# Six late blocks of keys and values in place of eight, their context loaded by ScalarE's queue, late parts in other memory

## What was changed

- `EARLY` is 26, so 6 blocks are late, not 8.
- The late jobs beyond the first four are spread evenly over 34 units (`late_before`); before, it was five in every nine units.
- The context of block n + 3 is loaded by ScalarE's queue, when ScalarE takes the first keys of block n; before, by SyncE's queue after the store of block n.
- Late key parts get memory of their own (`k_room`); one of two late context parts moves within `pexp_all`, and one of the two late value areas moves into it. Before the exponentials ScalarE waits only for the stores of the latter.
- Group 0's rows of maxima: the half for e = 0 by SyncE's queue, ahead of the stores of the last two blocks; the half for e = 1 by ScalarE's queue, after its late jobs.
- Group 2's keys and queries are loaded after the last store; before, among the stores.

```diff
-            v_st_late = [sb("v_st_late", [P, H // GH, VC, GH * HV], F32, sc),
-                         vst[1][:, :, :].rearrange("p (g c) f -> p g c f", g=H // GH)]
+            k_room = sb("k_part_late", [P, NKP * 512], F32, sc)
+        pexp = pexp_all[:, :]
+        v_st_late = [pexp[:, 0:H // GH * VC * GH * HV].rearrange("p (g c f) -> p g c f", g=H // GH, c=VC),
+                     vst[1][:, :, :].rearrange("p (g c) f -> p g c f", g=H // GH)]
...
-        c_part_late = [late_parts(room[:, 3072:4096]), late_parts(pexp_all[:, 0:1024])]
-        k_part_late = [pexp_all[:, 1024 + 512 * i:1536 + 512 * i].bitcast(F16).rearrange("p (i n) -> p i n", i=2)
+        c_part_late = [late_parts(room[:, 3072:4096]), late_parts(pexp[:, 2560:3584])]
+        k_part_late = [k_room[:, 512 * i:512 * (i + 1)].bitcast(F16).rearrange("p (i n) -> p i n", i=2)
                        for i in range(NKP)]
...
-        EARLY = (B - 1) * NPB
+        EARLY = B * NPB - 6
...
-        LATE_BESIDE = {0: 1, 1: 1, 2: 1, 3: 1}
-        LATE_PERIOD, LATE_IN_PERIOD = 9, (1, 3, 4, 6, 8)
+        def late_before(unit):
+            return 4 + min(len(LATE_JOBS) - 4, unit * (len(LATE_JOBS) - 4) // (PAIRS + 2))
...
-        def late_before(unit):
-            n = sum(LATE_BESIDE.values()) + sum(i % LATE_PERIOD in LATE_IN_PERIOD for i in range(unit))
-            return min(n, len(LATE_JOBS))
...
@@ SyncE's queue
             one_rows(1)
             load_keys(1, 0)
+            store_projection(EARLY)
+            load_keys(1, 1)
             load_values(0)
-            late(EARLY)
-            load_keys(1, 1)
-            late(EARLY + 1)
+            for n in range(EARLY + 1, EARLY + 4):
+                store_projection(n)
+            sp.wait_ge(s_mxt, 1)
+            max_rows(sp, 0, 0)
+            for n in range(EARLY + 4, len(proj_blocks)):
+                store_projection(n)
             load_keys(2, 0)
-            late(EARLY + 2)
             load_keys(2, 1)
-            late(EARLY + 3)
             load_queries(2)
             one_rows(2)
-            late(EARLY + 4)
-            late(EARLY + 5)
-            sp.wait_ge(s_mxt, 1)
-            max_rows(0)
-            late(EARLY + 6)
-            late(EARLY + 7)
-            context_stored(sp, len(proj_blocks))
+            sp.wait_ge(s_vp, 2 * len(proj_blocks))
             one_rows(3)
...
                 if g >= 1:
                     sp.wait_ge(s_pv, g * CH)
+                else:
+                    context_stored(sp, len(proj_blocks))
                 load_values(g + 1)
@@ ScalarE
                 n, part, i = LATE_JOBS[j]
-                if part == "k" and i == 0 and n + 1 < len(proj_blocks):
-                    ctx_high(n + 1)
+                if part == "k" and i == 0:
+                    if n + 1 < len(proj_blocks):
+                        ctx_high(n + 1)
+                    if n + 3 < len(proj_blocks):
+                        load_block_of_context(act, n + 3)
                 (take_keys if part == "k" else take_values)(2 * n + i, bank[j % 2])
...
             for j in range(4, len(LATE_JOBS)):
+                if j == late_before(PAIRS + 3):
+                    act.wait_ge(s_mxt, 1)
+                    max_rows(act, 0, 1)
                 late_taken(j)
-            context_stored(act, len(proj_blocks))
+            if late_before(PAIRS + 3) == len(LATE_JOBS):
+                act.wait_ge(s_mxt, 1)
+                max_rows(act, 0, 1)
+            act.wait_ge(s_vst[0], 64 * 8)
```

More of the change, by code:

```diff
@@ L747, in head_rows, with max_rows, load_block_of_context @@
             return slice(HALF * e, HALF * e + n)
+        def max_rows(eng, g, e):
+            at = HALF * e + X_MAX
+            for b in range(P // 32):
+                dst = qs[g % NBK][at:at + 3, :, :].rearrange("i p (t b n) -> i (p t) b n", t=2, n=32)[:, :, b, :]
+                eng.dma_start(dst, prt_rows[32 * b + 12 * e:32 * b + 12 * e + 12, :]).then_inc(s_mrow, 16)
+        def load_block_of_context(eng, n):
+            b, c = proj_blocks[n]
+            if n >= 3:
+                eng.wait_ge(s_clo, n - 2)
+            eng.dma_start(cT_of(n), a["ctxT"][b].rearrange("(k p) n -> p k n", p=P)[:, :, c * 512:(c + 1) * 512])\
+                .then_inc(s_cT[n % 3], 16)
         def context_stored(eng, blocks=EARLY):
@@ L824, in store_projection @@
                         sp.dma_start(v_scr[b * 4 + g, :, cb:cb + VC, :], v_st_of(vb)[:, g]).then_inc(s_vst[vb % 2], 16)
[L826 to L831, removed]
             for n in range(EARLY):
-                load_block_of_context(n)
+                load_block_of_context(sp, n)
                 if n >= 3:
@@ L918, in load_values @@
                 sp.dma_start(vst[g % 2][:, :, :], v_scr[g]).then_inc(s_vl[g % 2], 16)
[L920 to L925, removed]
             def one_rows(i):
@@ L934, in _ @@
             sp.wait_ge(s_xz, 32)
-            load_block_of_context(EARLY)
+            load_block_of_context(sp, EARLY)
             load_keys(0, 0)
@@ L938, in _ @@
             one_rows(0)
-            load_block_of_context(EARLY + 1)
-            load_block_of_context(EARLY + 2)
+            load_block_of_context(sp, EARLY + 1)
+            load_block_of_context(sp, EARLY + 2)
             sp.wait_ge(s_init4, NBK)
@@ L988, in _ @@
                     sp.wait_ge(s_pv, g * CH)
+                else:
+                    context_stored(sp, len(proj_blocks))
                 load_values(g + 1)
                 sp.wait_ge(s_mxt, g + 2)
-                max_rows(g + 1)
+                for e in range(2):
+                    max_rows(sp, g + 1, e)
             def self_io(sa, scr):
```

## What the kernel has to compute

```python
B, S, S2, D, H, HD = 4, 256, 4096, 256, 16, 16
x = x + L0_xattn(layernorm(x), ctx_1024, ctx_1024)
x = x + L0_attn(layernorm(x))
x = x + L0_ffn(layernorm(x))                 # routed and shared experts
# the second layer's cross-attention
Q = (layernorm(x) @ Wq + bq).reshape(B, S, H, HD)
KV = (ctx_1024 @ Wkv + bkv).reshape(B, S2, 2, H, HD)
attn = softmax(where(key_padding_mask, -inf, Q @ K.T * HD ** -0.5))
x = x + (attn @ V) @ Wo + bo
x = x + L1_attn(layernorm(x)) ...            # and the last layer's rest
```

## Baseline

| what | value |
|---|---|
| median of 3 executions | 1890.63 us (1886.94 to 1893.21) |
| the profiled execution's own time | 1882.98 us |
| its span in the profile | 1881.2 us |
| mean granted TensorE clock | 0.934 of full speed |
| TensorE busy / VectorE / ScalarE / GpSimd | 1638.9 / 1347.8 / 1095.7 / 276.7 us |
| chain that ended last, by engine | PE 43%, DVE 40%, POOL 4%, issue 4%, DMA 3%, ACT 3% |
| largest line of the chain | the first pass's reduction, L2357, 27% |
| L2357: count, mean | 512, 1214 ns |

### One profiled run, no edit

How to read it: one execution, slowest core, us unless ns; L and a number is a source line. 1 busy time by engine, 2 the same in 40 slices (tenths; PEclk the granted TensorE clock), 3 DMA queues, 4 the chain that set the end, 5 groups by cost and what they waited for, 6 DMA issues and landing times.

```text
span 1881.2 us, 35079 instructions
## 1 busy us (share of the span) xinstructions
PE 1638.9 (87%) x14028; PEld 896.3 (48%) x14028; DVE 1347.8 (72%) x2072; ACT 1095.7 (58%) x1962; POOL 276.7 (15%) x250
## 2 busy tenths in 40 slices
PE   6988867997999999768999999999999678786876
PEld 4665655665578886433333333333333333462352
DVE  5333343383759897557999999999991688747768
ACT  4312112886548883347999999999999107421620
POOL 3323002895110003231000000000000000000000
PEclk9999979999789999888999999999999778896978
DMA  8224010887236762696355335433300081018000
GB/s 332 74 84 128 2 46 24 289 283 244 98 134 231 237 229 79 118 248 133 62 86 98 62 62 90 94 62 67 81 25 2 18 102 48 1 51 130 4 1 23
DMA packets 144752, 196.65 MB, mean 105 GB/s; under 512 B 34550, under 2 KB 109960, under 8 KB 140328
## 3 DMA queue, kind: packets, MB, share of 16 engines
q1 hardware_dynamic: 142668, 190.02, 39.2%
q0 software_dynamic: 1728, 4.33, 0.7%
q10 hardware_dynamic: 192, 0.05, 0.0%
HBM read 142.94 MB, written 51.00 MB: 103 GB/s over the span
## 4 chain that ended last, share of the span: by engine, by line
PE 43%; DVE 40%; POOL 4%; issue 4%; DMA 3%; ACT 3%; SPq 2%; DVEq 0%; ACTq 0%; POOLq 0%
DVE mx_part L2357 27%; PE bank L1274 6%; PE pair L1316 6%; DVE mx L2476 3%; PE bank L1127 2%; PE bank L1445 2%; POOL k_part L2708 2%; PE pair L1509 2%; PE bank L1171 2%; PE pair L1668 2%; PE bank L311 2%; POOL c_lo L2701 1%; PE bank L253 1%; PE bank L1459 1%; PE pair L1630 1%
## 5 line engine op out<-in xcount | busy, mean ns | idle before, releaser
L2357 DVE TENSOR_REDUCE mx_part<-pair 128x2 f32<-128x1024 f32 x512 | 583.9, 1214 | 34.9 <-PE pair L1431 32.8
L1886 ACT ACTIVATE pexp_all<-bank 128x512 f32<-128x512 f32 x1024 | 551.9, 595 | 36.0 <-PE bank L1459 22.6
L1445 PE MATMUL bank<-pexp_all,vst 128*17 128x256 f32 x4096 | 321.4, 386 | 5.9 <-issue 5.9
L1431 PE MATMUL pair<-kst,qs 49*128 49x512 f16 x1024 | 199.8, 388 | 13.9 <-DVE mx_part L2357 9.7
L1459 PE MATMUL bank<-qs,kst 52*128 52x256 f16 x2048 | 203.0, 271 | 6.4 <-ACT pexp_all L1886 6.3
L1431 PEld LDWEIGHTS pair<-kst,qs 49*128 49x128 f16 x1024 | 49.7, 93 | 231.5 <-DVE mx_part L2357 185.2
L1459 PEld LDWEIGHTS bank<-qs,kst 52*128 52x128 f16 x2048 | 120.6, 95 | 63.1 <-ACT pexp_all L1886 24.6
L1904 ACT ACTIVATE pexp_all<-bank 128x512 f32<-128x512 f32 x128 | 67.6, 595 | 116.9 <-PE bank L1572 116.6
L1445 PEld LDWEIGHTS bank<-pexp_all,vst 128*17 128x17 f32 x4096 | 68.6, 95 | 114.5 <-issue 105.1
L1804 ACT ACTIVATE hid_f<-bank,b 128x256 f32<-128x256 f32 (+1 forms) x152 | 78.7, 519 | 40.5 <-PE bank L1274 36.3
L1316 PE MATMUL pair<-w_hi,hid_hi 128*128 128x256 f16 x368 | 100.3, 273 | 1.4 <-DVE w_lo L2179 1.4
(11 more groups left out here) (366 smaller groups left out, 3099.7 us busy)
## 6 DMA issues: line engine op xcount, KB each, us to landing
w_f<-in_w_all SPq DMA_DIRECT2D x34, 1024.0 KB, 6.5
kst<-k_scr SPq DMA_DIRECT2D x192, 128.0 KB
vst<-v_scr SPq DMA_DIRECT2D x16, 1088.0 KB, 5.4
ctx_sb<-in_ctx SPq DMA_DIRECT2D x16, 1024.0 KB, 4.9
v_scr<-v_st SPq DMA_DIRECT2D x48, 272.0 KB, 3.3
cT<-in_ctxT SPq DMA_DIRECT2D x24, 512.0 KB, 5.5
k_scr<-k_part SPq DMA_DIRECT2D x96, 128.0 KB, 3.4
kst<-in_ctxT SPq DMA_DIRECT2D x8, 512.0 KB, 10.2
```

Source lines behind the costliest of these rows:

```text
L1431: last = pe.matmul(pair[n % 2][:, e * 512:(e + 1) * 512], qs[g % NBK][rws, p, qt * P:(qt + 1) * P], kst[g % NBK][rws, p, kb * 512:(kb + 1) ...
L1445: last = pe.matmul(bank[3][32 * h:32 * h + HV, 0:S], vst[g % 2][:, c, h * HV:(h + 1) * HV], unit_exp[n % NUE][:, p * S:(p + 1) * S], start ...
L1886: act.activation(unit_exp[n % NUE], bank[SCORE_BANKS[n % 3]], ACT.Exp, scale=SCALE).then_inc(s_exp, 1)
L2357: dve.tensor_reduce(mx_part[:, :, 2 * p + qt, kb], pair[n % 2][:, :].rearrange("p (e k) -> p e k", e=2), X_AXIS, ALU.max).then_inc(s_mx, 1)
```

## Timing with the edit

About level: a run takes 0.28% less time than it did.

| | before | after |
|---|---|---|
| median, 20 executions each | 1888.62 us (1881.58 to 1893.48) | 1882.53 us (1877.08 to 1890.25) |
| ratio | | 0.9972, 95% interval 0.9959 to 0.9985 |
| the profiled execution, its span | 1882.98, 1881.2 us | 1880.43, 1878.7 us |
| mean granted clock | 0.934 | 0.932 |

A forecast was written before the change was run, and what follows sets the result against it. The last layer's long cross-attention was taken as bound by VectorE, so time is won only where it idles. Idle of 28.9 - 3 - 5 = 21 us removed, less 10.5 added, gives about 11 us: 1890.6 to 1879 us, range 1872 to 1887.

The forecast's parts named there:

- Two blocks added to the early loop: Early loop: each block is bound by TensorE on the chain of waits, 2.59 + 2.63 us; two moved there add 10.5 us.
- Two blocks fewer take "little more" off the entry: Cross-attention's entry: two fewer late blocks save little beyond the other terms, as VectorE's reductions set the pace.
- The context load from ScalarE's queue: Mid-entry: issued near 778 us, not 800.16, the load lands before it is wanted, removing VectorE's 15.76 + 1.81 us idle.
- New waiting for key slots: Entry: with four key-part slots, the third late block's keys wait for the first's store behind key loads; 5 us given back.
- Freeing the group's start: Group's start: key parts elsewhere and earlier maxima's rows remove VectorE's 5.84 + 5.51 us idle, except perhaps 3 us of pipeline filling.
- Late keys of group 2: SyncE's queue: the third group's keys, loaded after the last stores, come late, stalling the first group over 15 us; then 1895 us.

## Looking back

### Why the time lay in the forecast range with only half the forecast gain

Forecast was a gain of 11 us, to 1879 us; measured were 5.3 us by the ratio 0.9972 (0.9959 to 0.9985), 1882.53 against 1888.62 us. The time lies in the stated range of 1872 to 1887 us, which reached to within 2 us of the kernel before. By the ratio it belongs to the outcome "within 0.3%", which was given 0.10, where "faster by over 0.3%" had 0.86. The mechanisms named were mostly there; two terms of the sum were not what they were said to be.

**Main cause.** The cross-attention's entry (from the first late context load to the turning of the second group's maxima; its larger part, from VectorE's first reduction on, is called the first pass here) became 16.7 us shorter, 137.6 to 120.9 us, and two more blocks made the early loop 10.5 us longer, 134.2 to 144.7 us; their difference, 6.2 us, is close to the measured gain. The entry did not give the forecast 21 us because the late blocks had to wait for a slot for their key parts. ScalarE waited 11.9 us for the store of the first late block's keys. That store was ready at 796.1 us and went out at 811.4 us, behind the queries' stores and loads and 4.6 us of key loads on the same in-order queue, and took 7.4 us to land. With the stores of the first three late blocks put ahead of those loads, and nothing else changed, VectorE's 11.97 us of idle there were gone, the entry took 109.8 us, 11.1 less, and the kernel 1876.03 us, a ratio of 0.9931 (0.9903 to 0.9958). That is 6.5 to 7.7 us of the kernel for 11.1 us of the entry, from four executions and one profile; the rest is not accounted for.

- **Two blocks added to the early loop, 10.5 us, as a block is bound by TensorE there: right in size, the reason only in part.** The loop grew by 10.5 us. At its beginning and end the chain of waits shows TensorE's 2.59 + 2.63 us for a block; between them, from about 336 to 431 us of the profile before, it runs mostly over GpSimd's making of the low parts, at 4.6 to 5.6 us a block from 345 to 360 us. TensorE was busy for 123.80 and GpSimd for 113.25 of the 130 us from 316 to 446 us. That both paces lie so close together is why the price came true, and that is luck.
- **Two blocks fewer take "little more" off the entry: this step missed.** With the two blocks late again the entry grew by 8.4 us and the early loop shrank by 9.6 us; the kernel's median fell by 2.7 us, to 1879.84 us, with overlapping intervals of the ratios. So they take off about as much as they cost, and no gain of this part is shown. That kernel had 28 jobs beside 34 units in place of 20, and nearly all of the growth is in VectorE's waits under 1.5 us (13.7 us in all, against 6.0); how much a wider spacing would have saved was not run.
- **The context load from ScalarE's queue, 17.6 us of VectorE idle removed: right that it goes.** Loads went out at 790.6, 797.6 and 806.2 us and the fourth late block's context was waited for no more. But 17.6 us was the size of the last wait in that place, not of what its removal gives: 12.7 us of idle stayed. With these loads given back to SyncE's queue the first pass grew by 4.6 us only, and the kernel by 5.8 us (ratio 1.0003, 0.9982 to 1.0023).
- **New waiting for key slots, 5 us: this step was mis-sized.** The forecast named the mechanism, four slots and a store behind key loads, but gave no working for the 5 us. VectorE's idle there was 12.7 us (11.97 + 0.77), 7.7 more. The store's landing alone took 7.4 us, with the key loads issued just before still under way. With only the first block's store moved ahead, the second block's, behind 12 x 128 + 1088 KB of loads, took 11.1 us to land and stalled VectorE for 10.9 us; the kernel stayed at 1882.29 us.
- **Freeing the group's start, 11.35 us of idle with 3 us of filling left: nearly right.** 0.9 us was left, 2 better than forecast. With the wait for all stores put back, 5.45 us of idle returned, and the ratio rose to 0.9990 (0.9967 to 1.0013). The other 5.9 us were not split between the earlier rows of maxima and the earlier last stores.
- **Late keys of group 2, the strongest way to the other side: did not come about.** VectorE had no wait for them, and with those loads back in their old place the first pass took 94.2 us, against 94.5.

The entry's sum thus reads 28.9 us of idle, less 12.7 that stayed in the middle and 0.9 at the start: 15.3 us, against 16.1 us measured in the first pass (most of the difference lies in VectorE's other small waits), where 21 us were forecast. The effect of fewer late blocks is inside these numbers and cannot be added to them.

Open stays how much of the 2.0 us that the experts' stretch took longer is chance; the early loop of six kernels with 26 early blocks took 143.5 to 147.2 us with the same instructions, so differences of this size between two profiles bear nothing.

### What to carry to other kernels

The idle time in front of a wait's end is an upper bound of what its removal gives: list every wait that ends in the same few microseconds (here a context load and, hidden behind it, the store that frees a slot) and subtract the next one. When slots are recycled through an in-order transfer queue, put the stores that free them ahead of loads whose users come later; here this took 11 us from the entry and 6.5 us from the kernel, while the two blocks moved elsewhere won nothing that can be seen. Price a transfer by the bytes in flight when it is issued, ahead of it in its queue and beside it, not by its median landing.

### What the runs showed of the hardware

- A 128 KB transfer of a late key store landed in 2.4 us at best and 3.7 us at the median in the changed kernel, but the one waited for, right behind 6 x 128 KB of loads on the same queue, in 7.4 us, and with the first store moved ahead one behind 12 x 128 + 1088 KB in 11.1 us. The bytes ahead in the queue are not all of it: behind the same 6 x 128 KB the same transfer took 5.1 us in the kernel whose context loads were back on SyncE's queue, where no 512 KB load of ScalarE's queue was in flight beside it; and in the kernel before, one behind 6 x 128 + 1088 KB took 7.4 us. The Trainium skill's page "DMA: Bandwidth & Descriptors", section "Queues, rings and completion order", states that each DMA engine takes a ring's descriptors in order and goes round-robin between queues; these landings agree with that.
- The 512 KB context loads landed in 3.9, 4.2 and 8.4 us from ScalarE's queue and in 7.6, 9.9 and 5.3 us when given back to SyncE's. This does not compare the queues: the two quick ones were issued at 790.6 and 797.6 us, before group 1's key loads, and the one of 8.4 us at 806.2 us, just ahead of them. What the second queue changed for certain is the issue: the load that had been waited for left 19.2 us after the entry's start, where it had left after 42.3 us. The same page of the Trainium skill, section "Issuing engines are not separate DMA queues", states that issuing from several engines saves only the sequencer's time. The runs do not settle that: a single pair, both issued at 820.51 us in the kernel with eight late blocks, speaks against it, ScalarE's 512 KB landing in 6.8 us and SyncE's 272 KB store, behind its own queue's bytes, in 8.1 us.
- TensorE's clock made the stall longer than its cause. After 9.9 us without a matmul, the value job at 820.9 us took 2.74 us, where one at 821.4 us in the kernel with three stores ahead, with no such pause before it, took 1.42. The busy times by stretch, kernel after and then the kernel with three stores ahead (columns: stretch, its length, busy times of PE, PEld, DVE, ACT and POOL, granted clock, DMA share, GB/s), show a mean granted clock of 0.72, between the levels of 1.2 and 2.4 GHz, and of 1.00:

```profile
808.00:832.00 24.00, 13.57 (x71) 6.25 (x71) 11.08 (x10) 7.09 (x11) 7.42 (x5) 0.72 0.99 246
```

```profile
808.00:832.00 24.00, 21.82 (x138) 10.08 (x134) 22.32 (x21) 13.96 (x21) 13.22 (x9) 1.00 0.82 225
```
